# The last chunk's down projection in a bank of its own, accumulated behind each gate, with the residual prepared ahead

**Trace summary.** The page is one execution under the profiler, slowest core; times in us unless marked ns, Lnnn a source line. Parts: engine busy times, 40 slices in busy tenths (PEclk is TensorE's granted clock), DMA queues, the critical chain, the costliest instruction groups (busy, mean ns, idle before and its releaser), DMA issues. The chain is left out here.

```text
span 881.3 us, 23006 instructions
## 1 busy us (share of the span) xinstructions
PE 810.2 (92%) x8866; PEld 538.0 (61%) x8866; DVE 614.4 (70%) x1230; ACT 587.6 (67%) x1749; POOL 501.3 (57%) x239
## 2 busy tenths in 40 slices
PE   4889999999999999988978878999999999999986
PEld 2466657666666766644667535766766666666652
DVE  3799869888898997537162357786767777686632
ACT  1477888787878888524522228877878787878751
POOL 4888848576776766020000058885868576676700
PEclk9899999999999999999999969999999999999998
DMA  6233311112121211054684412111211112110210
GB/s 204 69 80 96 133 34 41 38 36 50 25 52 23 49 25 38 13 142 128 168 228 112 168 36 49 38 42 33 49 32 43 38 36 50 25 44 19 50 38 24
DMA packets 55840, 57.31 MB, mean 65 GB/s; under 512 B 5386, under 2 KB 40628, under 8 KB 55348
## 3 DMA queue, kind: packets, MB, share of 16 engines
q1 hardware_dynamic: 55732, 55.84, 24.2%
HBM read 27.25 MB, written 3.41 MB: 35 GB/s over the span
## 5 line engine op out<-in xcount | busy, mean ns | idle before, releaser
L1043 POOL TENSOR_TENSOR rn<-smax,exp_half 128x16 f32<-128x16 f32 x64 | 187.6, 2932 | 22.1 <-DVE smax L920 20.2
L800 ACT ACTIVATE arena<-bank,mx 128x128 f32<-128x128 f32 x512 | 181.2, 406 | 1.2 <-DVE mx L890 1.2
L1053 POOL TENSOR_TENSOR arena<-arena,rn 128x1024 f32<-128x1024 f32 x64 | 121.9, 1905 | 99.1 <-DVE arena L902 96.5
L1036 POOL TENSOR_TENSOR arena<-arena 128x1024 f32<-128x1024 f32 x64 | 151.2, 2362 | 47.6 <-DVE arena L881 47.5
L374 POOL TENSOR_TENSOR rstd<-vare,exp_half 128x4 f32<-128x4 f32 x28 | 29.5, 1054 | 193.8 <-DVE vare L368 193.8
L800 ACT ACTIVATION_READ_ACCUMULATOR arena<-bank,mx 128x1 f32 x512 | 126.2, 247 | 0.0
L879 DVE TENSOR_TENSOR arena<-bank,arena 128x512 f32<-128x512 f32 x128 | 87.3, 682 | 15.4 <-PE bank L475 14.6
L781 ACT ACTIVATE vk<-bank 128x512 f32<-128x512 f32 x64 | 38.2, 597 | 87.2 <-PE bank L486 87.2
L890 DVE TENSOR_REDUCE mx<-bank 128x4 f32<-128x512 f32 x128 | 82.2, 683 | 18.0 <-PE bank L531 16.9
L418 PE MATMUL bank<-arena,w 128*128 128x512 f32 (+1 forms) x192 | 89.3, 611 | 2.5 <-DVE xa L385 0.9
L902 DVE TENSOR_TENSOR arena<-arena,rsum 128x512 f32<-128x512 f32 x128 | 82.8, 688 | 2.2
(11 more groups left out here) (171 smaller groups left out, 1489.6 us busy)
## 6 DMA issues: line engine op xcount, KB each, us to landing
vk<-vk SPq DMA_DIRECT2D x128, 128.0 KB, 2.3
arena<-kpad SPq DMA_DIRECT2D x32, 512.0 KB, 7.0
arena<-xa SPq DMA_DIRECT2D x32, 128.0 KB, 2.3
arena<-xb SPq DMA_DIRECT2D x32, 128.0 KB, 2.3
arena<-in_wqkv SPq DMA_DIRECT2D x4, 768.0 KB, 5.1
rotd<-arena SPq DMA_DIRECT2D x1, 2048.0 KB, 7.4
arena<-rotd SPq DMA_DIRECT2D x2, 1024.0 KB, 7.9
x_main<-in_x SPq DMA_DIRECT2D x4, 256.0 KB, 4.2
```

Of the source, the lines that this page charges most:

```text
L800: last = act.activation(prob[:, r, j, :], SC[r][:, j * P:(j + 1) * P], ACT.Exp, bias=mx[:, 4 * r + j:4 * r + j + 1], accum_out=esum[:, t % ...
L1036: pool.tensor_tensor(t1[t % 2], t1[t % 2], t2[t % 2], ALU.add).then_inc(s_add, 1)
L1043: pool.tensor_tensor(rn[:, :], smax[:, t % 2, :], exp_half[:, :], ALU.pow).then_inc(s_rn, 1)
L1053: pool.tensor_tensor(qkn[t % 2].rearrange("p (h d) -> p h d", d=DH), t1[t % 2].rearrange("p (h d) -> p h d", d=DH), bc(rn[:, :].unsqueeze( ...
```

**Timings so far.**

| | us |
|---|---|
| median of 3 runs (lowest to highest) | 883.31 (879.31 to 884.22) |
| profiled execution: its own time | 883.27 |
| profiled execution: span in the trace | 881.3 |
| TensorE busy | 810.2 (92%) |
| VectorE busy | 614.4 (70%) |
| ScalarE busy | 587.6 (67%) |
| GpSimd busy | 501.3 (57%) |
| mean granted TensorE clock, share of full | 0.983 |

**Computes.**

```
def macaron_half(x):                       # twice: before and after the mixer
    y = layernorm(x)
    for l in range(2):                     # DEPTH
        y = y + local_attention(shift_token(y)) @ wo[l]
        h = layernorm(shift_token(y)) * ln_g[l] + ln_b[l]
        a, g = split(h @ w1[l] + b1[l])    # 2 x 341 columns
        y = y + (a * gelu(g)) @ w2[l] + b2[l]
    return x + 0.5 * y
def mixer(x):
    h = layernorm(x)                       # in_proj, causal conv of width 4, silu,
    return x + state_space(h)              # long convolution, gate, out_proj
```

**Change tried.**

`last_downs` replaces `down_blocks` for the last chunk of each half: it accumulates in bank 5 (`TK`) and waits for each gate by itself. `prepare_last` computes `xa = (xb + b2) * 0.5` and `x_main = x_main + xa` on VectorE: in the first half behind `norm_vare` of the third mixer chunk, in the second half before the gates of the last chunk. `finish_last` then makes one pass, `x_main = 0.5 * TK + x_main`. Since `s_fin` now counts the preparation, two later waits on it become waits on `s_mac`. The helper `link` (an operation and a wait for its own end) only moves up in the file.

```diff
+        def last_downs(pe, m, us):
+            cg = LCHUNKS * (m + 1) - 1
+            for u in us:
+                f = HB_ORDER[u]
+                w = HB[f][1]
+                pe.wait_ge(s_hid, FB * cg + u + 1)
+                last = pe.matmul(TK[:, :], w2[0:w, DEPTH - 1, f, :], hid[0:w, f, :], start=(u == 0), stop=(u == FB - 1))
+            if FB - 1 in us:
+                last.then_inc(s_down, 1)
...
+        def link(dve, ins):
+
+            linked[0] += 1
+            ins.then_inc(s_link, 1)
+            dve.wait_ge(s_link, linked[0])
+
+        def prepare_last(dve):
+
+            q = CHUNKS - 1
+            link(dve, dve.tensor_scalar(xcols(xa, q), xcols(xb, q), par[:, DEPTH - 1, 2:3], 0.5, ALU.add, ALU.mult))
+            dve.tensor_tensor(main(q), main(q), xcols(xa, q), ALU.add).then_inc(s_fin, 1)
+
+        def finish_last(dve, m):
+            cg = LCHUNKS * (m + 1) - 1
+            dve.wait_ge(s_down, cg + 1)
+            dve.wait_ge(s_fin, cg + 1)
+            dve.scalar_tensor_tensor(out=main(CHUNKS - 1), in0=TK[:, :], scalar=0.5, in1=main(CHUNKS - 1),
+                                     op0=ALU.mult, op1=ALU.add).then_inc(s_mac, 1)
...
# macaron_pe, second half
             up_block(pe, last_l, third)
             if m:
-                pe.wait_ge(s_hid, FB * (cg + 1) + FB)
-                down_blocks(pe, last_l)
+                last_downs(pe, m, range(FB))
...
# macaron_dve
                 norm_vare(dve, MIX_N[2], TQ)
+                prepare_last(dve)
                 norm_scale(dve, MIX_N[2], TQ, xcols(xa, 2))
             else:
                 finish_chunk(dve, cg)
                 norm_vare(dve, n, QB)
                 norm_scale(dve, n, QB, y)
+            if m:
+                prepare_last(dve)
             for u in range(FB):
                 gate_block(dve, cg + 1, u)
             if m:
-                finish_chunk(dve, cg + 1)
+                finish_last(dve, m)
...
# mixer_pe, behind project_in(0, 0) and project_in(0, 1)
-            pe.wait_ge(s_hid, FB * cg + FB)
-            down_blocks(pe, DEPTH - 1)
+            last_downs(pe, 0, range(FB))
...
# mixer_pe, behind own_tile(1)
-            pe.wait_ge(s_fin, LCHUNKS)
+            pe.wait_ge(s_mac, CHUNKS)
...
# mixer_dve
             convolve(0)
-            finish_chunk(dve, LCHUNKS - 1)
+            finish_last(dve, 0)
             convolve(1)
...
# mixer_sync
                 elif g == 7:
-                    sp.wait_ge(s_fin, LCHUNKS)
+                    sp.wait_ge(s_mac, CHUNKS)
```

More of the change, by code:

```diff
@@ L449, in finish_chunk @@
                                          op0=ALU.mult, op1=ALU.add).then_inc(s_mac, 1)
+        linked = [0]
+        def link(dve, ins):
[12 more added lines that the diff above has]
+                                     op0=ALU.mult, op1=ALU.add).then_inc(s_mac, 1)
         def macaron_pe(pe, m):
@@ L1175, in power_step @@
             last.then_inc(s_pw, 1)
[L1177 to L1183, removed]
         def spread_powers(dve, c):
```

**Outcome.** About level: a run takes 0.38% less time than it did.

| | before | after |
|---|---|---|
| median (lowest to highest), 20 runs each | 882.72 us (878.30 to 887.27) | 880.00 us (874.69 to 882.49) |
| ratio, 95% interval | | 0.9962 (0.9950 to 0.9974) |
| profiled execution: its own time, span | 883.27, 881.3 us | 882.32, 880.4 us |
| TensorE / VectorE busy | 810.2 / 614.4 us | 812.1 / 615.9 us |

The kernel is faster by 0.38%, with an interval of 0.26 to 0.50%: of 882.72 us that is 3.4 us, between 2.3 and 4.4. The ratio is not that of the two medians, which lie 2.72 us apart (0.9969); both figures are in the interval. The busy times of the engines hardly moved; the gain is one of order.

The account below looks back on a forecast made before the run. The prediction took the end of the second half as a chain with no engine full: 2.45 us saved there plus 0.2 in the middle, about 2.7 us off 883.31, gives 880.6 us, range 878.2 to 883.6.

Parts of the forecast that it names:

- Four of the six down matmuls leave the path: End of second half: downs of blocks one and two run before the third gate ends, taking 1.72 us off the path.
- One VectorE pass leaves the path: End of second half: one of two VectorE passes behind the downs goes, with its gap, 0.75 us.
- The preparing passes cost nothing: Both halves: they fit VectorE idle time, before the first gate and in 2.10 us before the norm scale, some 0.7 us each.
- The stated way to a slower kernel: Mixer start: preparing passes slow GpSimd's power or overrun the norm scale, delaying gates and projections; 885 us, over 0.5% slower 0.04.
- At the start of the mixer block by block gains nothing: Middle: downs start when TensorE comes free of the projections, all gates already written, so waiting for each block gains nothing.
- the missing pass at most 0.28 us: Middle: one pass less starts chunk 3's centring earlier, by at most TensorE's 0.28 us idle before it; 0.2 counted.
- The sum: Whole kernel: 2.45 us at the end plus 0.2 in the middle, about 2.7 us or 0.3% of 883.31, giving 880.6 us.
- within 0.5%: Whole kernel: time changes by no more than 0.5% either way, chance 0.86; faster by more 0.10, slower by more 0.04.

**Why the prediction held, and where one of its terms was too small.**

The main cause of the gain is the end of the kernel. From the end of the last gate to the end of the last VectorE pass it took 4.42 us before and 1.91 us after, and nothing else runs there that could hide the difference; the store behind it takes 2.5 us in both. This stretch is called the tail here. With the change kept in the second half alone the kernel took 880.41 us against 882.64 (ratio 0.9975, 0.9962 to 0.9988); kept in the first half alone it took 882.91 (0.9997, 0.9976 to 1.0018). The whole change measured 880.00 us against 882.72, ratio 0.9962 (0.9950 to 0.9974).

Point by point:

- **Four of the six down matmuls leave the path, 1.72 us.** Right to the hundredth in size. With the downs run block by block but both VectorE passes left behind them, the tail was 2.70 us: 4.42 - 1.72. That they fit in time was in part luck. The prediction held that these four, at 0.43 us each, just fit between the printed end of the up projections (872.91 us) and the end of the last gate (874.42), but that is only 1.51 us, 0.21 short of 1.72. They fit because a matmul starts before the printed end of the one ahead of it: after the change the first down starts at 874.31, 0.16 us before the ups' printed end (867.47 + 7.00 = 874.47). From there to the start of the last block at 876.03 it is 1.72 us, and the gate had ended only 0.05 us before. The new bank is needed for it: with the downs run block by block but left in the bank that the last gelu reads, the tail was 3.63 - 2.85 = 0.78 us shorter than with one wait for all gates, and the new bank adds 0.94.
- **One VectorE pass leaves the path, 0.75 us.** Nearly right: 0.79 us. With the downs waiting for all gates, so that only the prepared residual was left, the tail was 3.63 us. Two passes took 0.75 and 0.69 us with 0.04 between them; the single one takes 0.69, so the longer pass and the gap went. (The two terms that the prediction names make 2.47 us; it wrote 2.45.) The two parts add up: 1.72 + 0.79 = 2.51, the whole of 4.42 - 1.91.
- **The preparing passes cost nothing.** Right, in both places. They take 0.48 and 0.69 us; at the end 3.26 us of VectorE idle time remain behind them, and at the start of the mixer 0.98 of the earlier 2.10 us (the prediction, with 0.7 us for each, wrote half a microsecond, where its own numbers give 0.7). The stated way to a slower kernel, that they slow GpSimd's power of the same norm, did begin: the power took 1.18 us instead of 1.01. It stayed harmless, because TensorE is still busy with up projections then: the weight load that needs the power waited 0.51 us for it instead of 0.34, but the matmuls behind it started 1.80 us after the first of these up projections before and after, and the norm scale 2.26 us after the variance pass. At most 0.16 us was left there: the load started at 394.29 us, its matmuls at 394.45.
- **At the start of the mixer block by block gains nothing, and the missing pass at most 0.28 us.** The first part is right: with one wait for all gates, the stretch from the first projection to the first Toeplitz matmul was 30.69 us, as in the full change, and with the waits for each gate but two passes it was 31.24, as before (31.26). The second part is the step that was mis-sized: the prediction bounded the pass by 0.28 us and put 0.2 into the sum; it is worth 0.57 us there, twice the bound. The 0.28 us was the idle time printed in front of the centring matmul, and this stop of TensorE cost more than that. In a stream the centring starts 0.44 us after the four transposes in front of it start (402.20 - 401.76); with the stop it started 0.87 us after them (400.58 - 399.71), and the next matmuls followed it after 0.97 instead of 0.86 us. That makes 0.43 + 0.11 = 0.54 of the 0.57 us.
- **The sum.** 2.51 + 0.57 = 3.1 us by the traces, against 2.7 predicted, and 3.4 (2.3 to 4.4) by the timed ratio. The predicted 880.6 us is 0.6 from the median, 880.00. The point and "within 0.5%" held, but the sum was low by the term above; that the two medians lie 2.72 us apart, almost the predicted 2.7, is chance, since the low term should have made them differ.

TensorE's printed durations overlap in a stream: the two centring matmuls are printed as 1.02 us long, but the next ones start 0.86 us after them. The idle column starts only where the printed end of the last one lies (399.71 + 0.60 = 400.31, and 0.28 us later the centring at 400.58). The Trainium skill, in "TensorE: Matmul & The Clock Gate", section "Step-by-step: what each phase is for", says that the drain of one matmul overlaps the fill of the next, so that an isolated matmul pays what a stream hides; this trace is in line with it, with 0.86 us for a pair in the stream and 0.97 behind a stop, but no run here shows which part of the stop costs the 0.11.

What remains open: the timed runs alone don't resolve the 0.57 us, since its interval reaches from -2.1 to +1.6 us. That no other place gained rests on the traces of single executions, one for each kernel. In the pair before and after, everything outside the tail, the start of the mixer and one clock dip (1.70 us) sums to 0.5 us, 0.36 of it ahead of every changed instruction. But the stretch between the start of the mixer and the last gate, 448.68 us before and 448.75 after, scatters from 445.85 to 448.98 over all seven traces, so a gain or loss of 1 us there is not excluded.

**What to carry to other kernels.**

At the end of a kernel no work is left to hide behind, so what stands between the last input and the store counts in full (2.51 us off the tail were 2.5 off the end): accumulate what is ready into a bank that nobody still reads, and fold everything that doesn't depend on the last result into the operand that the last pass adds. Here each part could be priced from the timeline in advance to 0.04 us, and the two added up (1.72 + 0.79 = 2.51), since each takes its own instructions off the same chain. Whether work fits into a gap is to be counted from start to start, too: here four matmuls fitted into a gap that, by the printed ends, was 0.21 us too short for them. Price a stop of TensorE by the distance between starts with and without it, not by the printed idle time: 0.28 us of idle stood for 0.54 us here.

**What the runs showed of the hardware that was not expected.**

GpSimd's power on 128 x 4 elements took 1.18 us in every kernel in which the two preparing VectorE passes ran beside it (four traces) and 1.01 us in every one in which they did not (three). This is the power of the third mixer chunk's norm, at the end of the first half. The two timelines, with the passes (first half alone changed):

```profile
391.22 0.48 DVE L473 TENSOR_SCALAR xa<-xb,par 128x512 f32<-128x512 f32 x1
391.38 1.18 POOL L374 TENSOR_TENSOR rstd<-vare,exp_half 128x4 f32<-128x4 f32 x1 [9.69 <-DVE vare L368]
...
391.74 0.69 DVE L474 TENSOR_TENSOR x_main<-x_main,xa 128x512 f32<-128x512 f32 x1
```

and without them (second half alone changed):

```profile
390.66 1.01 POOL L374 TENSOR_TENSOR rstd<-vare,exp_half 128x4 f32<-128x4 f32 x1 [9.69 <-DVE vare L368]
```

The Trainium skill, in "SBUF — State Buffer", section "SBUF: two separate sides", says that VectorE and GpSimd share a pair of ports, which a VectorE instruction needs in some modes or when it has two inputs in SBUF, and that the one that comes second is blocked for the other's whole instruction. The traces agree only that GpSimd is held up, by 0.17 us; that is less than the 0.32 us that the first pass still ran when the power's span began (391.38 to 391.70). The second pass, with two inputs in SBUF, ran from 391.74 to 392.43 inside the power's span (391.38 to 392.56) and took 0.69 us, as it does at the end of the kernel with GpSimd idle. So neither engine was blocked here for the whole of the other's printed span, though spans on GpSimd are rough. No run here separates the two passes.

Single clock dips moved up to half as much time as the whole change: 1.70 us at the one described with the result, 1.36 us between two executions here. In the up projections ahead of the last gates the granted clock went to half in every trace, behind 2.7 us in which TensorE waited for GpSimd and VectorE (1.94 and 0.78 us). In five traces it was at half when they began; in the two others (the second half alone changed, and the downs block by block with nothing prepared) it fell within their first microsecond. How long it stayed low differed between executions of nearly the same code: the twelve matmuls took 7.00 us in the kernel after, between 6.95 and 7.11 in five others, and 8.36 us with the first half alone changed. The windows of the latter, the clock behind POOL's column, show half speed (1.2 GHz) for 5.9 us and then nearly full:

```profile
864.10:868.00 3.90, 3.90 (x5) 1.71 (x6) 0.00 (x0) 0.08 (x1) 0.00 (x0) 0.50 0.00 0
868.00:870.00 2.00, 2.00 (x3) 0.54 (x2) 0.75 (x1) 0.61 (x1) 0.00 (x0) 0.50 0.00 0
870.00:872.50 2.50, 2.47 (x6) 0.76 (x4) 0.75 (x1) 0.68 (x1) 0.00 (x0) 0.99 0.00 0
```

That is part of why spans of single executions say little here (877.7 us with the second half alone changed, 880.4 with the whole change), while the two distances compared above, from the last gate to the last VectorE pass and from the mixer's first projection to its first Toeplitz matmul, repeat to 0.03 us.
